# Choosing two experts per token in 17 VectorE steps, with the sum of the two shares taken by ScalarE and GpSimd, and one choice for the last pair

## The chip, the cores and the metric

The kernel runs on the 8 NeuronCores of one Trainium2 chip. Each core takes 8 of the 64 images, and no core talks to another. The metric is the device time in microseconds of the slowest core. On a core, TensorE multiplies matrices, VectorE and ScalarE work on its results in PSUM and on SBUF, GpSimd works on SBUF alone, and SyncE issues the transfers. In the rows they are PE (PEld for its weight loads), DVE, ACT, POOL and SP. The engines run side by side and wait for each other by semaphores only.

## The reference, cut to what matters

```
x = x + conv_lstm(group_norm(x))           # diagonal recurrence over 63 anti-diagonals
t = tokens(x)                              # (64 images, 1024 tokens, 64 channels)
t = t + mamba(layer_norm(t), fwd) + mamba(layer_norm(t) reversed, bwd)
t = t + experts(layer_norm(t))

def experts(x):                            # 8 experts, the best 2 per token
    probs = softmax(x @ router_w + router_b)
    top_p, top_i = top_k(probs, 2)
    top_p = top_p / sum(top_p)             # the two shares
    return sum over the two of share * (x @ expert_w[e] + expert_b[e])
```

Two facts about the shares matter here. Dividing by the sum of the two makes the softmax's own sum cancel. With the best logit subtracted first, the best expert's exponential is 1 and the second's is exp(d), where d is the second logit less the best; the sum is then 1 + exp(d).

## The kernel before, in words

A core works on four pairs of images. First comes the recurrence of all eight images (the first fifth of the span), then for each pair a **front** and a **chunk stage**. A front computes the projections and convolutions of a pair in 40 numbered **fills**: TensorE writes fill j into one of four PSUM banks, and ScalarE or VectorE reads it out. Fills 0 to 3 are "bc", 4 to 11 "x", 12 to 19 "z", 20 to 27 "e" (decay exponentials), 28 to 31 "bt" and 32 to 39 "xt". TensorE may write fill j only when fill j - 4 has been read (a z fill that begins a couple waits for fill j - 3).

Between the fills of the second, third and fourth front stands the end of the pair before: output projection, second layer norm, router, choice of experts, expert products. The table `SCHED` gives for each such step the number of the fill behind which an engine puts it; each engine has its own number for its own part of a step. The engines take their instructions strictly in this order, so an engine that waits for a step holds up the fills that stand behind it. The last pair has no front after it: its end is written out by hand in functions named `late`, in halves of 512 tokens, and nothing runs beside it.

The steps that the change touches, with the lines of the profile:

- **Second norm.** VectorE adds the projected output (L1449), takes the mean (L1328, L1330), centres (L1334); ScalarE squares (L993, `act_norm_square`); VectorE sums the squares (L1338); GpSimd takes the root (L1714, L1716); VectorE scales (L1353); TensorE transposes (L528, `turn_experts`, behind fill 20); ScalarE copies (L1082, `copy_normed`); TensorE forms the logits (L651, L652, `route`, 8 couples of a bias product and a router product).
- **Choice** (`select`, L1473 to L1495). Twenty-one VectorE steps, each waiting for the one before: the best expert by maximum, mask and rank, then the second (12 steps); the exponentials, which ScalarE makes beside it (L1086), times the mask; sum of the shares, reciprocal, division; and three bf16 parts of the share with two remainders. In the last pair it runs twice, on 64 columns a half, with L1176 as ScalarE's part.
- **Shares.** TensorE transposes the parts (L661; last pair L799), ScalarE copies them (L1091; L1179), TensorE spreads each share over its expert's rows (L670; L791), VectorE multiplies the tokens (L1506; L1608), TensorE sums over the experts (L686; L812). The last pair also adds the tokens themselves (L785) and the experts' biases (L805) by matmul.

## Time and profile before

| what | us |
|---|---|
| median of 3 runs (642.51, 647.92, 664.80) | 647.92 |
| the profiled execution | 642.33 |
| its span on the slowest core, core 3 | 640.5 |
| spans of the other cores | 631.4 to 639.0 |
| busy on core 3: TensorE, VectorE, ScalarE, GpSimd | 523.8, 416.7, 331.8, 257.3 |

Busy time is a sum over stages that have different limits, so it tells little about a step. TensorE is busy for 82% of the span, and on the chain of waits that ended last it holds 56%, VectorE 21%, ScalarE 13%. Each text below names a time from the start of core 3's span unless it names another core. The pair whose front begins near 358 us serves as the example; the fronts 119.5 us earlier and later repeat it.

### The profile page before, as it was taken

The page shows a single profiled execution, that of the slowest core. Times are in us where ns is not written, and L with a number is a line of the kernel's source. Part 1 is how long each engine was busy: PE and PEld are TensorE (multiplying, and loading weights), DVE is VectorE, ACT ScalarE, POOL GpSimd, SP SyncE. Part 2 cuts the span into 40 slices and gives each one's busy share as a digit, 9 for nine tenths or more (in the row PEclk, how much of TensorE's full clock was granted, in tenths as well). Part 3 has the DMA queues.
Part 4 walks back from the last instruction along what each step waited for, and adds up shares of the span by engine and source line. Part 5 has one row for each costly group of instructions (what it writes and reads, how often), then busy time and mean ns, then how long its engine had stood idle before and what let it go on. Part 6 is the DMA issues. An engine that isn't in the chain of part 4 may idle for free.

```text
span 640.5 us, 18754 instructions; the slowest of 8 cores (631.4 to 640.5 us)
## 1 busy us (share of the span) xinstructions
PE 523.8 (82%) x7912; PEld 323.0 (50%) x7912; DVE 416.7 (65%) x858; ACT 331.8 (52%) x738; POOL 257.3 (40%) x365
## 2 busy tenths in 40 slices
PE   0069999728978989979898996998989899899487
PEld 0057776612346763345486432646752354585251
DVE  0648778634645855867768486875955867765674
ACT  0065555456564669482355875614669481357400
POOL 0114555400537860422388207207950522497000
PEclk9999999857995979989878999796979969889759
DMA  8300001110600100620110032201000620100021
GB/s 221 110 3 5 4 5 37 59 46 0 132 0 2 37 3 0 132 65 1 35 36 3 1 69 63 67 2 35 3 3 1 131 66 1 35 4 4 3 64 33
DMA packets 10572, 24.33 MB, mean 38 GB/s; under 512 B 2524, under 2 KB 5752, under 8 KB 9464
## 3 DMA queue, kind: packets, MB, share of 16 engines
q1 hardware_dynamic: 8952, 21.58, 13.8%
q10 hardware_dynamic: 1536, 1.55, 1.0%
q8 instruction: 62, 1.02, 0.7%
q14 instruction: 22, 0.18, 0.1%
HBM read 6.87 MB, written 3.67 MB: 16 GB/s over the span
## 4 chain that ended last, share of the span: by engine, by line
PE 56%; DVE 21%; ACT 13%; issue 4%; POOL 2%; ACTq 2%; DMA 1%; DVEq 0%; POOLq 0%
PE ps L479 9%; PE ps L583 7%; PE ps L861 5%; PE ps L876 5%; PE ps L605 4%; DVE sb_work L1627 4%; PE ps L686 3%; PE ps L528 3%; PE ps L578 3%; PE ps L594 3%; PE ps L885 2%; PE ps L670 2%; ACT sb_work L1012 2%; DVE sb_work L1422 2%; DVE sb_work L1334 2%
## 5 line engine op out<-in xcount | busy, mean ns | idle before, releaser
L1206 ACT ACTIVATE sb_work<-ps 128x512 f32<-128x512 f32 x128 | 71.4, 599 | 63.3 <-PE ps L848 63.2
L1627 DVE TENSOR_TENSOR sb_work<-sb_work,ps 128x512 f32<-128x512 f32 x96 | 61.5, 682 | 45.9 <-ACT sb_work L1211 32.7
L479 PE MATMUL ps<-sb_work 64*64 64x128 f32 (+31 forms) x2536 | 82.6, 268 | 4.1 <-issue 2.0
L1708 POOL TENSOR_TENSOR sb_work<-sb_work,sb_hdelta 128x512 bf16<-128x512 f32 x32 | 37.3, 1200 | 113.4 <-DVE sb_work L1389 113.4
L479 PEld LDWEIGHTS ps<-sb_work 64*64 64x64 f32 x2536 | 67.3, 142 | 14.4 <-DVE sb_work L1310 10.3
L1743 POOL TENSOR_TENSOR sb_work<-sb_work 128x256 f32<-128x256 f32 x56 | 43.8, 801 | 46.0 <-DVE sb_work L1422 46.0
L861 PE MATMUL ps<-sb_work 32*128 32x128 f32 x256 | 54.3, 341 | 6.5 <-DVE sb_work L1627 6.2
L583 PE MATMUL ps<-sb_work,sb_wc 128*128 128x512 f32 x128 | 57.3, 598 | 0.0
L1751 POOL TENSOR_TENSOR sb_work<-sb_work 128x512 f32<-128x512 f32 x32 | 40.6, 1267 | 34.2 <-ACT sb_work L1206 34.1
L1769 POOL TENSOR_TENSOR sb_work<-sb_work 128x256 f32<-128x256 f32 x64 | 48.2, 773 | 8.1 <-DVE sb_work L1654 8.0
L861 PEld LDWEIGHTS ps<-sb_work 32*128 32x128 f32 x256 | 40.9, 224 | 18.4 <-PE ps L861 8.2
L1690 POOL TENSOR_TENSOR sb_work<-sb_work 128x128 f32<-128x128 f32 (+30 forms) x62 | 24.6, 397 | 61.5 <-ACT sb_work L988 35.0
L876 PE MATMUL ps<-sb_work 128*32 128x128 f32 x1024 | 45.2, 326 | 0.6 <-DVE sb_work L1654 0.3
L1316 DVE TENSOR_TENSOR ps<-ps,sb_work 64x128 f32<-64x128 f32 (+30 forms) x124 | 33.4, 269 | 14.3 <-ACT sb_work L988 9.9
L1035 ACT ACTIVATE sb_work<-ps,sb_cols 128x512 f32<-128x512 f32 x48 | 31.5, 685 | 18.5 <-PE ps L583 16.7
L583 PEld LDWEIGHTS ps<-sb_work,sb_wc 128*128 128x128 f32 x128 | 23.4, 189 | 31.6 <-issue 30.9
L1722 POOL TENSOR_TENSOR sb_work<-sb_work 128x1024 f32<-128x1024 f32 x8 | 18.7, 2359 | 51.3 <-DVE sb_work L1418 51.3
L1506 DVE TENSOR_TENSOR sb_work<-sb_work,ps 128x512 f32<-128x512 f32 x48 | 30.8, 684 | 12.2 <-PE ps L670 11.9
L876 PEld LDWEIGHTS ps<-sb_work 128*32 128x32 f32 x1024 | 32.2, 129 | 10.4 <-issue 5.0
L528 PE MATMUL ps<-sb_ident,sb_work 128*128 128x128 f32 x120 | 25.2, 361 | 13.9 <-DVE sb_work L1353 10.2
L982 ACT ACTIVATE ps<-ps 128x128 f32<-128x128 f32 (+31 forms) x63 | 14.8, 236 | 40.3 <-PE ps L479 40.2
L1654 DVE SCALAR_TENSOR_TENSOR sb_work<-sb_work,sb_cols,ps 128x256 f32<-128x256 f32 x64 | 28.2, 476 | 9.8 <-PE ps L885 9.8
(218 smaller groups left out, 1083.4 us busy)
## 6 DMA issues: line engine op xcount, KB each, us to landing
sb_work<-sb_work SPq DMA_DIRECT2D x44, 256.0 KB, 4.7
sb_work<-t_scratch SPq DMA_DIRECT2D x3, 512.0 KB, 4.1
out<-sb_work SPq DMA_DIRECT2D x6, 256.0 KB, 3.4
sb_work<-in_x SPq DMA_DIRECT2D x4, 256.0 KB, 8.0
sb_work<-in_x ACTq DMA_DIRECT2D x4, 256.0 KB, 6.8
sb_work<-sb_work SPq DMA_DIRECT2D x8, 128.0 KB, 2.4
t_scratch<-sb_work SPq DMA_DIRECT2D x1, 768.0 KB, 4.1
sb_reset<-in_reset SPq DMA_DIRECT2D x1, 512.0 KB, 8.0
```

What stands on the lines that cost most here:

```text
L479: ins = mm(to(h), w[rows, m], rhs[rows], start=start, stop=stop, skip_group_check=True, tile_position=(C * h, C * (h ^ GATE_AT[g][2])))
L528: t = nc.tensor.transpose(dst[:, Q * (k % KH):Q * (k % KH + 1)], src[:, Q * k:Q * k + Q], ident[:])
L583: ins = mm(o, wc[:, e, jj, 0:DI], xs[:, a:a + HALF], start=jj == 0, stop=jj == 1)
L861: ins = mm(ps[:, 4, Q * q:Q * q + Q], BCS[p0:p0 + 32, b, Q * c:Q * c + Q], C4[p0:p0 + 32, q, Q * c:Q * c + Q], start=True, stop=True, tile ...
L876: ins = mm(ps[hs, bank, ys], XDT[:, q, c, hs], LMS[k % 2][:, q, h, :], start=q % 2 == 0, stop=k == 0, skip_group_check=True, tile_position ...
L1206: do(LMS[k % 2][:, q, :, :], ps[:, q, :].rearrange("p (h t) -> p h t", h=HEADS), ACT.Exp, bias=0.0).then_inc(exp_done.sem, 1)
L1316: tt(ig[mine], gate(GATE_I, n, h, N), GG[par][other, 0:N], ALU.mult).then_inc(ig_done, 1)
L1627: tt(LM[:, q, :, :], LM[:, q, :, :], ps[:, 4, Q * q:Q * q + Q].unsqueeze(1).to_broadcast([P, HEADS, Q]), ALU.mult).then_inc(m_done.sem, 1)
L1708: tt(V[:, k, :, :], W2[:, Q * k:Q * k + Q].unsqueeze(1).to_broadcast([P, HEADS, Q]), hdelta[:].unsqueeze(2).to_broadcast([P, HEADS, Q]), A ...
L1743: tt(hv(XDEC[:, k % 2, 2 * e:2 * e + 2, :]), hv(XDT[:, 2 * e:2 * e + 2, c, :]), ZT[:, c, 2 * e:2 * e + 2, HEADS:2 * HEADS].unsqueeze(3).to ...
L1751: tt(LM, LM, GS[k % 2].unsqueeze(1).to_broadcast([P, HEADS, Q]), ALU.mult).then_inc(mp_done.sem, 1)
L1769: tt(SZ[:, qs, cs], SZ[:, qs, cs], XC[:, qs, cs], ALU.mult).then_inc(yg_done.sem, 1)
```

## The change

Four things change.

1. In `select`, the sum of the two shares, the reciprocal and the division leave VectorE, and so does the last remainder's separate copy. ScalarE makes 1/(1 + exp(d)) from the difference d that VectorE has after step 7, as exp(-ln(1 + exp(d))): three activations on 16 columns. GpSimd multiplies the exponentials with it. VectorE masks the result, and writes the second remainder straight into the third bf16 part. It has 17 steps.
2. The last pair makes one choice for all 1024 tokens instead of one per half, when the logits of both halves are there (`LOGITS_AT` is one bank).
3. In the last pair TensorE therefore transposes both halves' shares before it spreads any.
4. ScalarE's square of the centred tokens, `act_norm_square`, goes from 9 to 13 in the table.

```diff
-    act_softplus=-1, act_square=-1, act_rms1=-1, act_rms0=2, act_u=8, act_norm_square=9, pool_root=8, dve_decayed_c=41,
+    act_softplus=-1, act_square=-1, act_rms1=-1, act_rms0=2, act_u=8, act_norm_square=13, pool_root=8, dve_decayed_c=41,
...
                 def shares_last(n):
                     u = HALVES[n]
-                    pe.wait_ge(selh_step[u], sel_step.per)
+                    await_(pe, sel_step, t, sel_step.per)
...
                 shares_last(0)
+                shares_last(1)
                 await_(pe, share_done, t, 1)
                 for i in range(NST):
                     spread_last(i)
                 biases_last(HALVES[0])
-                shares_last(1)
...
                 await_(act, sel_step, t, 2)
                 do(LG[1], LG[0], ACT.Exp, bias=0.0).then_inc(rt_exp.sem, 1)
+                await_(act, sel_step, t, 7)
+                do(LGS[:, 0, :], LGS[:, 2, :], ACT.Exp, bias=0.0).then_inc(rt_exp.sem, 1)
+                await_(act, rt_exp, t, 2)
+                do(LGS[:, 0, :], LGS[:, 0, :], ACT.Ln, bias=1.0).then_inc(rt_exp.sem, 1)
+                await_(act, rt_exp, t, 3)
+                do(LGS[:, 0, :], LGS[:, 0, :], ACT.Exp, scale=-1.0, bias=0.0).then_inc(rt_exp.sem, 1)
...
-                await_(dve, rt_exp, t, 1 if u is None else mine + 1)
+                await_(dve, rt_norm, t, 1)
                 then(tt(G[1], G[1], G[3], ALU.mult))
-                then(nc.vector.reduce_sum(LGS[:, 0, ns], G[1], axis=AX_X))
-                then(nc.vector.reciprocal(LGS[:, 0, ns], LGS[:, 0, ns]))
-                then(tt(G[1], G[1], wide(0), ALU.mult))
...
-                for m in range(SHARE_PARTS):
+                for m in range(SHARE_PARTS - 1):
                     then(cp(part(m), G[1]))
-                    if m < SHARE_PARTS - 1:
-                        then(tt(G[1], G[1], part(m), ALU.subtract))
+                    left = G[1] if m < SHARE_PARTS - 2 else part(m + 1)
+                    then(tt(left, G[1], part(m), ALU.subtract))
...
-                select(t, first)
-                select(t, second)
+                select(t, LOGITS_AT, 2)
...
+            def norm_shares(t):
+                await_(pool, rt_exp, t, 4)
+                tt(LG[1], LG[1], LGS[:, 0, :].unsqueeze(2).to_broadcast([P, 16, NE]), ALU.mult).then_inc(rt_norm.sem, 1)
```

GpSimd runs `norm_shares` in a front behind its root (L1716) and ahead of its part of the decayed "c" rows (L1722), and in the last pair as its last instruction.

On ScalarE, in a front: the row with sb_ucol is the step behind fill 8, the rows L1035 read fills 9 and on (x fills with sb_cols, z fills without), L993 is the square, L1082 the copies of the transposed tokens. Before:

```order
L1049 ACTIVATE sb_work<-sb_work,sb_ucol 128x1024
L1035 ACTIVATE sb_work<-ps,sb_cols 128x512
L993 ACTIVATE sb_work<-sb_work 128x1024
L1035 ACTIVATE sb_work<-ps,sb_cols 128x512 x2
L1035 ACTIVATE sb_work<-ps 128x512 x7
L1082 ACTIVATE sb_work<-ps 128x512 x2
```

and now, up to the added activations on 128x16:

```order
L1049 ACTIVATE sb_work<-sb_work,sb_ucol 128x1024
L1035 ACTIVATE sb_work<-ps,sb_cols 128x512 x3
L1035 ACTIVATE sb_work<-ps 128x512 x2
L993 ACTIVATE sb_work<-sb_work 128x1024
L1035 ACTIVATE sb_work<-ps 128x512 x5
L1082 ACTIVATE sb_work<-ps 128x512 x2
L1035 ACTIVATE sb_work<-ps 128x512
L1055 ACT_TABLE_LOAD
L1056 ACTIVATE sb_work<-sb_work 128x1024
L1039 ACTIVATE sb_work<-ps 128x512 x6
L1061 ACTIVATE sb_work<-ps 128x128 x2
L1086 ACTIVATE sb_work<-sb_work 128x128
```

The square now stands behind the reads of fills 9 to 13; before, it stood behind fill 9 alone. Behind L1086 come three activations on 128x16, and only then the reads of fills 26 and 27 (L1039) and of the bt fills (L1041).

On TensorE in the last pair, L785 adds the tokens, L799 transposes shares, L791 spreads them, L805 adds biases, L812 sums over experts. Before, and then now:

```order
L785 MATMUL ps<-sb_ident,sb_work 128x128 x8
L799 MATMUL ps<-sb_ident_bf,sb_shares 32x128 x16
L791 MATMUL ps<-sb_work,sb_share_of 128x512 x4
L805 MATMUL ps<-sb_work,sb_bpart 128x512 x3
L799 MATMUL ps<-sb_ident_bf,sb_shares 32x128 x16
L812 MATMUL ps<-sb_work,sb_expert 64x512 x2
```

```order
L785 MATMUL ps<-sb_ident,sb_work 128x128 x8
L799 MATMUL ps<-sb_ident_bf,sb_shares 32x128 x32
L791 MATMUL ps<-sb_work,sb_share_of 128x512 x4
L805 MATMUL ps<-sb_work,sb_bpart 128x512 x3
L812 MATMUL ps<-sb_work,sb_expert 64x512 x2
```

All 32 transposes of shares now stand ahead of the first spread.

## Rows read from the trace of the kernel before

**Rows 1.** Spans of the cores and their mean granted TensorE clock (share of full).

```profile
core 3: 640.5 us, clock 0.885
```

**Rows 2.** Chain that ended last, core 3, second front: start, us, engine and line.

```profile
385.24 0.45 PE ps L634 x4
...
397.19 1.22 DVE sb_work L1353
```

**Rows 3.** Timeline of TensorE, core 3, second front: start, us, instructions, [idle before <- releaser].

```profile
393.75 2.10 PE L586 MATMUL ps<-sb_work,sb_wz 64*128 64x512 f32 x8 [3.14 <-ACT sb_work L1035]
396.05 1.13 PE L586 MATMUL ps<-sb_work,sb_wz 64*128 64x512 f32 x4 [0.19 <-ACT sb_work L1035]
...
398.48 1.09 PE L528 MATMUL ps<-sb_ident,sb_work 128*128 128x128 f32 x8 [0.98 <-DVE sb_work L1353]
...
400.31 0.18 PE L651 MATMUL ps<-sb_biasrow,sb_ones_bf 128*128 128x16 bf16 x1 [0.53 <-ACT sb_work L1082]
...
402.46 1.01 PE L590 MATMUL ps<-sb_work,sb_sele 128*128 128x512 bf16 x2
```

**Rows 4.** Timeline of ScalarE, core 3, second front.

```profile
391.49 1.06 ACT L993 ACTIVATE sb_work<-sb_work 128x1024 f32<-128x1024 f32 x1 [5.52 <-DVE sb_work L1334]
...
394.91 2.06 ACT L1035 ACTIVATE sb_work<-ps 128x512 f32<-128x512 f32 x4 [0.24 <-PE ps L586]
...
407.21 0.30 ACT L1086 ACTIVATE sb_work<-sb_work 128x128 f32<-128x128 f32 x1
```

**Rows 5.** Timeline of TensorE, core 1, the stall in its second front.

```profile
386.64 5.49 PE L586 MATMUL ps<-sb_work,sb_wz 64*128 64x512 f32 x12 [3.13 <-ACT sb_work L1035]
```

**Rows 6.** Busy time by stretch, core 1: stretch, us, PE, PEld, DVE, ACT, POOL, granted clock, DMA, GB/s.

```profile
386.00:392.80 6.80, 6.16 (x15) 2.36 (x16) 3.37 (x4) 4.33 (x9) 3.38 (x3) 0.50 0.00 0
```

**Rows 7.** Timeline of VectorE, core 3, second front: first step of the choice, and thirteenth.

```profile
404.41 0.28 DVE L1473 TENSOR_REDUCE sb_work<-ps 128x16 f32<-128x128 f32 x1
...
408.29 0.29 DVE L1486 TENSOR_TENSOR sb_work<-sb_work 128x128 f32<-128x128 f32 x1
```

**Rows 8.** Groups of ScalarE by form, core 3: line, tiles, shapes, count | busy us, mean ns.

```profile
L998 ACT ACTIVATE sb_work<-sb_work,sb_cols 128x16 f32<-128x16 f32 x4 | 1.2, 310 | 0.0
```

**Rows 9.** Groups of GpSimd by form, core 3.

```profile
L1772 POOL TENSOR_TENSOR sb_work<-sb_work 128x128 f32<-128x128 f32 x24 | 9.7, 406 | 0.0
```

**Rows 10.** Timeline of TensorE, core 5, second front: the transposes of the shares.

```profile
409.50 0.63 PE L661 MATMUL ps<-sb_ident_bf,sb_shares 128*32 128x128 bf16 x32 [0.68 <-DVE sb_shares L1493]
```

**Rows 11.** Timeline of VectorE, core 3, last pair: first step of both choices, and their last.

```profile
609.58 0.23 DVE L1473 TENSOR_REDUCE sb_work<-ps 128x8 f32<-128x64 f32 x1 [3.02 <-PE ps L779]
...
619.97 0.20 DVE L1493 CAST sb_shares<-sb_work 128x64 bf16<-128x64 f32 x1
```

**Rows 12.** Timeline of TensorE, core 3, last pair.

```profile
605.41 2.32 PE L772 MATMUL ps<-sb_ident,sb_work 128*128 128x128 f32 x8 [6.17 <-DVE sb_work L1582]
...
607.60 0.59 PE L779 MATMUL ps<-sb_router,sb_work 128*128 128x16 f32 x2
...
610.77 0.59 PE L779 MATMUL ps<-sb_router,sb_work 128*128 128x16 f32 x2
...
614.91 0.62 PE L799 MATMUL ps<-sb_ident_bf,sb_shares 128*32 128x128 bf16 x16
616.24 1.89 PE L791 MATMUL ps<-sb_work,sb_share_of 128*128 128x512 bf16 x4 [0.71 <-ACT sb_work L1179]
...
621.54 1.98 PE L812 MATMUL ps<-sb_work,sb_expert 128*64 128x512 f32 x4 [0.70 <-DVE sb_work L1608]
...
624.41 1.98 PE L812 MATMUL ps<-sb_work,sb_expert 128*64 128x512 f32 x4
...
632.62 1.08 PE L812 MATMUL ps<-sb_work,sb_expert 128*64 128x512 f32 x4
...
634.17 1.08 PE L812 MATMUL ps<-sb_work,sb_expert 128*64 128x512 f32 x4
```

**Rows 13.** Busy time by stretch, core 3, last pair, with columns as in group 6.

```profile
600.50:627.30 26.80, 19.57 (x101) 11.15 (x101) 18.89 (x64) 5.04 (x12) 0.00 (x0) 0.50 0.17 40
```

More of the change, by code:

```diff
@@ L239, in build @@
         MEAN_AT, OUT_AT = {(0, 0): 5, (1, 1): 5, (0, 1): 0, (1, 0): 2}, {(0, 0): 5, (1, 1): 4, (0, 1): 1, (1, 0): 3}
-        TURN_AT, NORMED_AT, LOGITS_AT, SHARES_AT, SPREAD_AT = (4, 5), (2, 0), (3, 1), (2, 0), (4, 5, 0, 1)
+        TURN_AT, NORMED_AT, LOGITS_AT, SHARES_AT, SPREAD_AT = (4, 5), (2, 0), 3, (2, 0), (4, 5, 0, 1)
         tokens = lambda a: a.rearrange("p (n c) -> p n c", c=C)
@@ L295, in build @@
         x2_T, x2_done, rt_mm = signal("x2_T", 2), signal("x2_done", 2), signal("rt_mm", 1)
-        sel_step, rt_exp = signal("sel_step", 16 + 2 * SHARE_PARTS - 1), signal("rt_exp", 1)
+        sel_step, rt_exp, rt_norm = signal("sel_step", 13 + 2 * SHARE_PARTS - 2), signal("rt_exp", 4), signal("rt_norm", 1)
         hold_done = signal("hold_done", 1)
@@ L300, in build @@
         outs_done = signal("outs_done", 2)
-        lnh_step, lnh_act, selh_step, x2h_spread = ([sem(f"{n}{u}") for u in range(NU)] for n in ("lnh_step", "lnh_act", "selh_step", "x2h_spread"))
+        lnh_step, lnh_act, x2h_spread = ([sem(f"{n}{u}") for u in range(NU)] for n in ("lnh_step", "lnh_act", "x2h_spread"))
         UNITS_LAST = [(u, g, b) for u in HALVES for g in range(PAIRS) for b in range(2)]
@@ L776, in late @@
                     for k in range(KH * u, KH * u + KH):
-                        o = ps[:, LOGITS_AT[u], 2 * NE * (k % KH):2 * NE * (k % KH) + 2 * NE]
+                        o = ps[:, LOGITS_AT, 2 * NE * k:2 * NE * k + 2 * NE]
                         mm(o, ones_bf[:, 0:Q], biasrow[:], start=True, stop=False)
@@ L1172, in late @@
                     do(XN2T[:, HALF * u:HALF * u + HALF], ps[:, NORMED_AT[u], :], ACT.Copy).then_inc(x2_done.sem, 1)
-                for u in HALVES:
-                    ns = slice(8 * u, 8 * u + 8)
-                    act.wait_ge(selh_step[u], 2)
-                    do(LG[1][:, ns, :], LG[0][:, ns, :], ACT.Exp, bias=0.0).then_inc(rt_exp.sem, 1)
-                    n = HALVES.index(u)
+                route(t)
+                for n, u in enumerate(HALVES):
                     await_(act, share_mm, t, n + 1)
@@ L1450, in add_out, with select @@
                 await_(dve, o_add, t, 2)
-            def select(t, u=None):
+            def select(t, bank=6, ready=1):
                 step = [0]
-                N, n0 = (16, 0) if u is None else (8, 8 * u)
-                ns = slice(n0, n0 + N)
-                mine = None if u is None else HALVES.index(u)
+                N, ns, G = 16, slice(0, 16), LG
                 def then(ins):
                     step[0] += 1
-                    if u is None:
-                        ins.then_inc(sel_step.sem, 1)
-                        await_(dve, sel_step, t, step[0])
-                    else:
-                        ins.then_inc(selh_step[u], 1)
-                        dve.wait_ge(selh_step[u], step[0])
+                    ins.then_inc(sel_step.sem, 1)
+                    await_(dve, sel_step, t, step[0])
                 wide = lambda n: LGS[:, n, ns].unsqueeze(2).to_broadcast([P, N, NE])
                 ranks = rank[:].unsqueeze(1).to_broadcast([P, N, NE])
-                await_(dve, rt_mm, t, 1 if u is None else mine + 1)
-                logits = ps[:, 6 if u is None else LOGITS_AT[u], 0:N * NE].rearrange("p (n e) -> p n e", e=NE)
-                G = [a[:, ns, :] for a in LG]
+                await_(dve, rt_mm, t, ready)
+                logits = ps[:, bank, 0:N * NE].rearrange("p (n e) -> p n e", e=NE)
                 then(nc.vector.reduce_max(LGS[:, 0, ns], logits, axis=AX_X))
@@ L1727, in front @@
                     norm_root(before)
+                if before is not None:
+                    norm_shares(before)
                 decayed_c(t)
             def late(t):
-                pass
+                norm_shares(t)
             def chunks(t, before, behind):
```

## The prediction, made before the changed kernel ran

> **What bounds the kernel now.** I read four views, in this order. The spans of the cores: the time is that of core 3 [rows 1], 642.33 us for the whole execution against a span of 640.5 us, so 1.8 us lie outside. That execution is the kind I predict. It is at the low end of the three runs, 5.6 us under their median of 647.92, and the sum below is made against 642.33.
>
> Second, the chain of waits in a front. In the second front of core 3 it leaves TensorE when the projected output has been transposed (385.24 + 0.45), runs through the whole second norm on VectorE, ScalarE and GpSimd, and has its scaled tokens at 397.19 + 1.22 = 398.41 [rows 2]. The reader is to see that for those 12.7 us the fills are not what ends last; the norm is.
>
> Third, the timelines of TensorE and ScalarE there. ScalarE stands 5.52 us before the square [rows 4], since the square, put behind fill 9, waits for the centred tokens; TensorE runs out of banks at 393.75 - 3.14 = 390.61 and stands 3.14 us, then 0.19, then 0.98 before it transposes the scaled tokens at 398.48 [rows 3].
>
> Fourth, the last pair. Nothing runs beside it. VectorE's two choices are one unbroken row from 609.58 to 619.97 + 0.20 = 620.17 [rows 11], and TensorE goes there at half its clock, 0.50 granted or 1.2 GHz from 600.5 to 627.3 [rows 13], after a wait of 6.17 us [rows 12].
>
> **The change part by part.**
>
> *The square behind fill 13.* (The numbering starts at 0, so 13 in the table is fill 13, with fills 9 to 13 read first.) Four more reads, of fills 10 to 13, now stand ahead of it, in the 5.52 us that ScalarE idles. The last of these fills is ready at 390.61, where TensorE's stall begins, and its read takes about half a microsecond (four took 2.06 [rows 4]), so ScalarE is free again at about 391.2, before the square's 391.49. The norm is not late: cost 0. What does TensorE gain? It writes fills 14 to 20 early, without the 3.14 us stall. But its next work, the transposes, needs the scaled tokens at 398.41, and these don't move. The idle of 3.14 + 0.19 + 0.98 = 4.31 us [rows 3] therefore stays; it only gathers ahead of the transposes. I put some 0.8 us of it between fills, where ScalarE is in the square, and 3.5 us in one piece, up to 398.4. The direct gain is 0.
>
> What is late next is a matter of the clock. On core 1 the present stall of 3.13 us was followed by twelve z matmuls in 5.49 us [rows 5], at a granted clock of 0.50, 1.2 GHz, for 6.8 us [rows 6]. So a stall of this length can halve the clock. There, mostly fills with slack went slowly. If the clock falls out of the moved idle, the transposes and the router products run slowly, and the chain waits for both. The transposes take 1.09 us at the full clock [rows 3] and 2.32 at the low one [rows 12]: +1.23. Eight router couples take 402.46 - 400.31 = 2.15 us [rows 3]; at the low clock seven take 610.77 - 607.60 = 3.17, so eight 3.62 [rows 12]: +1.47. Together +2.7 us a front. Some is lost in slack, as the clock may fall in the middle of the transposes, and ScalarE has exponentials of two earlier fills to take before it needs a fill from behind the router. I take two thirds, **+1.8 us in each of three fronts, +5.4**. The bounds are 0 (clock doesn't fall, or the slack takes it) and 2.7.
>
> *Seventeen steps, in three fronts.* VectorE has four steps fewer. Twelve of its steps take 408.29 - 404.41 = 3.88 us, 0.32 each [rows 7], so it is free 1.3 us earlier unless it waits. ScalarE has three activations more, at 0.31 us each at most [rows 8], 0.93 us, and they stand ahead of its reads of fills 26 and 27 and of the bt fills, from which TensorE's next banks come. On core 5 TensorE waited 0.68 us for the choice before it transposed the shares [rows 10]; this wait goes, but the late banks cost up to 0.93 us. On core 3 TensorE came last, with nothing to gain. Bounds are -0.7 and +0.9 us a front; these two nearly cancel, and I take +0.1, **+0.3 in all**. GpSimd's multiplication, 0.41 us [rows 9], falls into an idle stretch of GpSimd; only its decayed rows are queued behind it, and they wait for a VectorE step behind the choice anyway.
>
> *One choice in the last pair.* It can start only with all logits, 610.77 + 0.59 = 611.36 [rows 12], instead of 609.58. Twelve steps end 3.88 later, at 615.24. The sum's way round: step 7 ends 2.26 us after the start, three activations 0.93, GpSimd 0.41, in all 3.60, so it is 0.28 us earlier than step 12 and hidden. Five steps more at 0.32 end at 616.85 instead of 620.17: VectorE saves 3.3 us.
>
> Not all of it arrives. From the shares' transposes to the first spread it is 616.24 - 614.91 = 1.33 us [rows 12], so the spreads start at 618.2. Four spreads take 1.89 and three bias products, as wide, about 1.42 at the low clock, and the first expert sum follows at 621.5, where it was before, 621.54. At the full clock both halve, and it follows at 619.85. The gain is 0 or 1.7 us by the clock alone. Then the sums: a step of sum and two spreads takes 624.41 - 621.54 = 2.87 us low and 634.17 - 632.62 = 1.55 full. Two such steps ran low, so a clock that returns before the sums gives 2 x 1.32 = 2.6 us more. The bounds are 0 and 4.3. TensorE's work now comes in one piece after the choice, where it was broken by waits of 0.71 and 0.70 us [rows 12], so I take a value nearer the top, **-2.7 us**.
>
> At 0.28 us the cover of GpSimd's product is thin. The Trainium skill (SBUF — State Buffer, "Who interferes with whom") says that VectorE instructions with two SBUF inputs contend with GpSimd instructions that read SBUF, and that the loser is blocked for the whole of the other. By that the product could wait for one step, 0.3 us by the steps' length, and the sum would be 645.4. No row here shows this pair of instructions.
>
> **Sum.** 642.33 + 5.4 + 0.3 - 2.7 = 645.3, so I forecast **645 us**, no change that can be told: a measurement of this kernel tells about 2%, 13 us, from no change.
>
> **The rivals.**
>
> *The clock doesn't charge for the moved idle.* The total idle is the same as now, and where it falls today it often costs nothing. Then only the last pair counts: 642.33 - 2.7 = 639.6, and 638 where the fronts also gain half a microsecond each, as core 5 allows. For it: the present stall costs core 3 nothing in its second front. Against it: the idle gets longer in one piece, and the work behind it has no slack.
>
> *The choice gets no shorter where it counts.* The change doesn't do what it says: VectorE waits at step 13 for the product, or the clock is low through spreads and biases, and the gain is the lower bound, 0; in the fronts slack takes the rest. 642.
>
> *Slower: the low clock lasts into the expert sums of the fronts.* The place is the eight steps of spreads and sums behind the choice, which run at 1.55 us each at the full clock; at the low one each costs 1.32 us more. If the clock falls before the transposes, the sparse router products follow, and the clock stays down until TensorE has been busy again for a while. Two low steps in each of three fronts add 7.9 us, with the 5.7 above and nothing gained in the last pair: 655.9, over 2% slower. That is the point from which it decides; three steps make 660. Against it: behind the choice TensorE has long unbroken work now.
>
> **The numbers.** The forecast has a chance of 0.48 (641 to 650, its bounds of 0 and 2.7 us a front and of the last pair); the first rival 0.32, at 638 to 640; the second 0.13, 641 to 643; the third 0.07. The range is 637 to 653: it leaves out the third rival and the outer bounds, some 0.15. Faster by over 2% would need 629.5, which only all lower bounds together come near (642.3 - 4.3 - 2.1 = 635.9): 0.03. Slower by over 2% is the third rival: 0.07. Within 2%: 0.90.
>
> **What would show it.** In the changed profile the square should start some 5.8 us after the projected output is transposed, as now (391.49 against 385.69). TensorE's idle before z fills should go, and an idle of about 3.5 us stand before the transposes of the scaled tokens. Their eight should take over 1.5 us and the router products over 3 on most cores; at 1.1 and 2.2 the first rival holds. VectorE should wait for nothing inside the last choice, which should take about 5.5 us from the last logits, and the first expert sum should come 8.5 to 10.2 us after these. If the fronts' sums run at 2.9 us a step, the third rival holds. The forecast is wrong if the square is late by more than half a microsecond, as then the whole norm moves with it.

## The result, and the profile after

The changed kernel takes 650.92 us (median of 20 runs, 645.48 to 669.41) where the kernel before took 644.12 (20 runs beside it). The ratio is **1.0093, 95% interval [1.0065, 1.0121]**: slower by about 6 us. The forecast was 645 us and no change that can be told; the range of 637 to 653 holds 650.92, but the interval is clear of 1. Ratios here are of undisturbed runs alone, so they can differ from the quotient of the medians.

The profiled execution took 653.35 us against 642.33 before. Its spans, the slowest core and the fastest, against [rows 1]:

```profile
core 2: 651.5 us, clock 0.869
...
core 6: 635.7 us, clock 0.892
```

TensorE in a front (timeline of core 7, second front: start, us, instructions, [idle before <- releaser]), against [rows 3]:

```profile
402.61 1.13 PE L586 MATMUL ps<-sb_work,sb_wz 64*128 64x512 f32 x4 [0.31 <-ACT sb_work L1035]
404.53 1.13 PE L586 MATMUL ps<-sb_work,sb_wz 64*128 64x512 f32 x4 [0.79 <-ACT sb_work L1035]
405.59 0.39 PE L590 MATMUL ps<-sb_work,sb_sele 128*128 128x512 bf16 x1
409.43 1.97 PE L528 MATMUL ps<-sb_ident,sb_work 128*128 128x128 f32 x8 [3.45 <-DVE sb_work L1357]
...
412.09 0.19 PE L651 MATMUL ps<-sb_biasrow,sb_ones_bf 128*128 128x16 bf16 x1 [0.26 <-ACT sb_work L1082]
...
415.31 0.59 PE L652 MATMUL ps<-sb_router,sb_work 128*128 128x16 f32 x2
...
424.21 0.63 PE L661 MATMUL ps<-sb_ident_bf,sb_shares 128*32 128x128 bf16 x32
```

Granted TensorE clock over the transposes and the router products, now on core 7 and before on core 3 (busy times by stretch, columns as in [rows 6]):

```profile
409.40:415.90 6.50, 6.21 (x34) 5.47 (x35) 4.06 (x4) 5.00 (x7) 0.00 (x0) 0.50 0.41 87
```

```profile
398.50:402.50 4.00, 3.48 (x34) 3.09 (x35) 3.02 (x3) 3.24 (x5) 0.00 (x0) 0.96 0.30 63
```

The stall of 3.14 us between z fills is gone. In its place TensorE stands 3.45 us in one piece ahead of the eight transposes, which take 1.97 us instead of 1.09. The router products run from 412.09 to 415.31 + 0.59 = 415.90, 3.81 us instead of 2.15 (3.76 from the first L652 on; that is the number given below). They do so at half clock, 0.50; before, it was 0.96. VectorE's first addition and ScalarE's square there (timelines of both):

```profile
396.61 1.28 DVE L1453 TENSOR_TENSOR sb_work<-sb_work,ps 128x512 f32<-128x512 f32 x2 [1.59 <-PE ps L634]
...
402.44 1.06 ACT L993 ACTIVATE sb_work<-sb_work 128x1024 f32<-128x1024 f32 x1
```

The square starts 402.44 - 396.61 = 5.83 us behind the addition; before, 391.49 [rows 4] less 385.79 on core 3, 5.70. So it is not late in this front, but what follows it is: the shares are transposed at 424.21, 27.60 us behind the addition.

The choice itself got no shorter in the fronts. VectorE stands inside it for GpSimd's product (same front, VectorE's thirteenth step):

```profile
421.44 0.29 DVE L1484 TENSOR_TENSOR sb_work<-sb_work 128x128 f32<-128x128 f32 x1 [1.47 <-POOL sb_work L1715]
```

It waits 0.78 to 1.47 us there in all 24 fronts, and the 17 steps take 6.1 to 6.8 us where the 21 took 6.55. ScalarE starts the exponentials for the sum only at 419.95, behind copies (L1061) that had waited for TensorE. In this front the wait cost nothing: TensorE transposes the shares without idle before, so its own work came last.

Some chunk stages lose more. Core 2 has one at half clock (busy time by stretch, columns as in [rows 6]) of a length that no chunk stage of the second and third pair of the kernel before has (20.5 us in all; the longest there is 13.7); it begins 460.8 - 385.96 = 75 us behind the addition of that front:

```profile
460.80:480.80 20.00, 20.00 (x355) 16.37 (x355) 12.98 (x23) 10.84 (x22) 11.14 (x17) 0.50 0.01 3
```

In the last pair, the timelines of VectorE, GpSimd and TensorE on core 2, against [rows 11] and [rows 12]:

```profile
625.85 0.29 DVE L1470 TENSOR_REDUCE sb_work<-ps 128x16 f32<-128x128 f32 x1 [4.83 <-PE ps L779]
...
628.91 0.41 POOL L1715 TENSOR_TENSOR sb_work<-sb_work 128x128 f32<-128x128 f32 x1 [21.53 <-ACT sb_work L1093]
629.09 0.37 DVE L1480 TENSOR_TENSOR sb_work<-sb_work 128x128 f32<-128x128 f32 x1
629.50 0.29 DVE L1481 TENSOR_TENSOR sb_work<-sb_work 128x128 f32<-128x128 f32 x1
629.82 0.29 DVE L1484 TENSOR_TENSOR sb_work<-sb_work 128x128 f32<-128x128 f32 x1
...
631.00 0.29 DVE L1491 TENSOR_TENSOR sb_shares<-sb_work,sb_shares 128x128 bf16<-128x128 f32 x1
...
631.34 1.04 PE L799 MATMUL ps<-sb_ident_bf,sb_shares 128*32 128x128 bf16 x32 [1.93 <-DVE sb_shares L1491]
...
635.25 1.08 PE L812 MATMUL ps<-sb_work,sb_expert 128*64 128x512 f32 x4
```

The one choice runs from 625.85 to 631.29, 5.44 us, and waits for nothing inside: GpSimd's product ends at 629.32, half a microsecond before the masking step at 629.82. Measured from the end of the last scaling step, the kernel ended 31.3 to 34.05 us later before and 29.6 to 31.9 now, 2.3 us less on average.

### The profile page after: what moved, and what is told of

Its sections match the earlier page's. It is cut to its first block, busy times and chain, and to the rows that moved or that the text cites. A ratio compares the mean times of both kernels' runs of the same rounds, so it can differ in the third digit from the quotient of the medians.

```text
span 651.5 us, 18719 instructions; the slowest of 8 cores (635.7 to 651.5 us)
## 1 busy us (share of the span) xinstructions
PE 528.9 (81%) x7901; PEld 330.1 (51%) x7912; DVE 409.8 (63%) x821; ACT 333.7 (51%) x749; POOL 258.0 (40%) x369
## 3 DMA queue, kind: packets, MB, share of 16 engines
q1 hardware_dynamic: 8952, 21.58, 13.7%
## 4 chain that ended last, share of the span: by engine, by line
PE 60%; DVE 17%; ACT 12%; issue 5%; POOL 2%; ACTq 2%; DMA 1%; DVEq 0%; POOLq 0%
PE ps L583 9%; PE ps L479 9%; PE ps L861 5%; PE ps L876 4%; PE ps L605 4%; PE ps L528 4%; DVE sb_work L1622 3%; PE ps L578 3%; PE ps L686 3%; PE ps L885 3%; PE ps L594 2%; ACT sb_work L1012 2%; PE ps L670 2%; DVE sb_work L1426 2%; PE ps L652 2%
## 5 line engine op out<-in xcount | busy, mean ns | idle before, releaser
L479 PEld LDWEIGHTS ps<-sb_work 64*64 64x64 f32 x2536 | 67.4, 142 | 13.9 <-DVE sb_work L1314 10.3
L583 PE MATMUL ps<-sb_work,sb_wc 128*128 128x512 f32 x128 | 61.8, 636 | 0.0
L1035 ACT ACTIVATE sb_work<-ps,sb_cols 128x512 f32<-128x512 f32 x48 | 31.9, 686 | 32.0 <-PE ps L583 29.8
L528 PE MATMUL ps<-sb_ident,sb_work 128*128 128x128 f32 x120 | 26.8, 381 | 23.1 <-DVE sb_work L1357 19.1
L1320 DVE TENSOR_TENSOR ps<-ps,sb_work 64x128 f32<-64x128 f32 (+30 forms) x124 | 33.4, 269 | 13.7 <-ACT sb_work L988 9.2
L583 PEld LDWEIGHTS ps<-sb_work,sb_wc 128*128 128x128 f32 x128 | 24.8, 200 | 34.0 <-issue 33.2
L885 PE MATMUL ps<-sb_work 32*32 32x128 f32 x896 | 35.2, 301 | 0.0
```

The lines of the kernel that those rows point to most:

```text
L479: ins = mm(to(h), w[rows, m], rhs[rows], start=start, stop=stop, skip_group_check=True, tile_position=(C * h, C * (h ^ GATE_AT[g][2])))
L528: t = nc.tensor.transpose(dst[:, Q * (k % KH):Q * (k % KH + 1)], src[:, Q * k:Q * k + Q], ident[:])
L583: ins = mm(o, wc[:, e, jj, 0:DI], xs[:, a:a + HALF], start=jj == 0, stop=jj == 1)
L885: ins = mm(ps[hs, bank, ys], ST[hs, q, :], ED[hs, q, Q * c:Q * c + Q], start=False, stop=True, skip_group_check=True, tile_position=(32 * ...
```

## The experiments

The theory is that the square's place costs, and that it does so through TensorE's clock; its rivals are named in the expectations. Each ratio is to runs of the kernel before on the same chip, beside the kernels tried with it: four groups of runs, in the order told (four, four, four and two kernels).

**The square back behind fill 9, the rest as changed.**

```diff
-act_norm_square=13
+act_norm_square=9
```

> The changed kernel with one number put back: the square stands behind fill 9 again (act_norm_square=9); the 17 steps, the sum on ScalarE and GpSimd and the one choice in the last pair stay. Theory A (the moved square gathers TensorE's idle ahead of the transposes, the clock halves there, and transposes and router products go slowly): the fronts are as before the change, eight transposes 1.1 us, router products 2.1 us, and 25.2 to 25.9 us from the norm's first addition to the shares' transposes; the last pair keeps its 2.3 us; ratio to before 0.994 to 0.998, some 641 us. Theory B (the fronts lose because three more activations stand ahead of ScalarE's reads and GpSimd's product ahead of VectorE): the shares' transposes stay at 27 us or more, ratio 1.005 to 1.012.

Measured: 637.2 us, ratio 0.9921 [0.9899, 0.9943]. The front of core 0 (timeline of TensorE) is the old one:

```profile
386.87 4.38 PE L586 MATMUL ps<-sb_work,sb_wz 64*128 64x512 f32 x12 [3.13 <-ACT sb_work L1035]
...
391.60 1.09 PE L528 MATMUL ps<-sb_ident,sb_work 128*128 128x128 f32 x8
...
395.21 0.37 PE L652 MATMUL ps<-sb_router,sb_work 128*128 128x16 f32 x2
...
404.59 0.63 PE L661 MATMUL ps<-sb_ident_bf,sb_shares 128*32 128x128 bf16 x32
```

The stall is back, the transposes take 1.09 us, and the shares are transposed at 404.59, 25.68 us behind the addition at 378.91. One number undone turns the change from a loss into a gain, as A says; the gain is a little over A's range. VectorE's wait inside the choice is 0.45 us at most here, and the choice takes 5.4 to 5.8 us.

**The square alone, in the kernel before.**

```diff
-act_norm_square=9
+act_norm_square=13
```

> The kernel before with one number changed: the square behind fill 13 (act_norm_square=13), the choice as it was with its 21 steps. Theory A: each front loses its 2.3 us and the chunk stage a long slow stretch now and then, and no gain in the last pair sets anything against it: ratio to before 1.011 to 1.015, some 652 us, router products 3.7 us in most fronts. Theory B: nothing of the loss is here, ratio 0.998 to 1.002, router products 2.1 us.

Measured: 648.53 us, ratio 1.0105 [1.0083, 1.0128]; B falls. The idle, the slow transposes and the late shares come with the square alone (TensorE of core 0, second front, whose addition starts at 386.61, so the shares come 27.52 us behind it):

```profile
399.43 1.97 PE L528 MATMUL ps<-sb_ident,sb_work 128*128 128x128 f32 x8 [3.45 <-DVE sb_work L1353]
...
414.13 0.63 PE L661 MATMUL ps<-sb_ident_bf,sb_shares 128*32 128x128 bf16 x32
```

**The changed kernel, with TensorE kept busy where it stood.** Fourteen matmuls of 512 columns into a bank that nothing reads, ahead of the wait for the scaled tokens (sele holds constants, ps bank 7 is free there):

```diff
 def turn_experts(t):
+    await_(pe, o_mul, t, 4)
+    warm(7, 14)
     await_(pe, ln_step[1], t, 5)
...
+def warm(bank, n):
+    for _ in range(n):
+        mm(ps[:, bank, :], ident_bf[:], sele[:].rearrange("p q m -> p (q m)"), start=True, stop=True, ...)
```

> The changed kernel with work added for nothing: ahead of its wait for the scaled tokens TensorE runs 14 bf16 matmuls of 512 columns into a free bank, some 3.1 us at the full clock, in the idle of 3.45 us. Theory A (it is the clock): eight transposes 1.1 us, router products 2.1 to 2.3, the shares' transposes 25.2 to 25.9 us behind the norm's first addition, and the kernel gets faster by added work: ratio to before 0.994 to 1.000. Theory C (it is the order: fills that come early leave TensorE late for another reason): the shares' transposes stay at 27 us or come later by the added work, ratio 1.009 to 1.02.

Measured: 635.53 us, ratio 0.9914 [0.9881, 0.9948]. On core 0 (TensorE, L642 is the added work):

```profile
393.62 3.19 PE L642 MATMUL ps<-sb_sele,sb_ident_bf 128*128 128x512 bf16 x14
397.24 1.09 PE L528 MATMUL ps<-sb_ident,sb_work 128*128 128x128 f32 x8 [0.43 <-DVE sb_work L1364]
```

and the granted clock from the transposes through the router products there:

```profile
397.20:401.50 4.30, 3.73 (x35) 3.02 (x35) 3.09 (x3) 3.47 (x5) 0.00 (x0) 1.00 0.29 62
```

The transposes wait for the same VectorE step as in the changed kernel, 12.8 us behind the addition, and then take 1.09 us, at the full clock; so they do in all 24 fronts. Work that computes nothing made the kernel faster, again by a little more than A's range. The wait was free; what it did to the clock was not. C falls.

**One choice of the old 21 steps in the last pair, nothing else.**

```diff
-    select(t, first)
-    select(t, second)
+    select(t, LOGITS_AT, 2)
```

> The kernel before with one choice for all 1024 tokens in the last pair, but of 21 steps as before the change; nothing else moves. By step lengths the choice takes 21 x 0.325 = 6.8 us from the last logits and ends some 2.0 us before the two halves did, and the first multiplication follows 1.4 to 2.1 us later, as the shares' transposes, copy and spread stand between: 13.0 to 13.7 us behind the norm against 13.64. Theory D (the gain of the last pair is VectorE's steps): 0 to 0.6 us gained, ratio 0.999 to 1.001. Theory E (the gain is TensorE's clock, since its work stands in one piece behind the one choice): the end comes 1.5 us or more earlier behind the norm though the first multiplication doesn't, ratio 0.996 to 0.998.

Measured: 639.56 us, ratio 0.9965 [0.9945, 0.9985]. Measured from the last scaling step, the choice ends 11.4 us later instead of 13.6, and yet the first expert sum comes at 15.7 to 15.9 us instead of 15.0. The end is at 32.0 to 33.1 instead of 31.3 to 34.05, as from the first sum on it takes 16.3 to 17.2 us instead of 16.3 to 19.1: fewer sums at the low clock, which speaks for E. But this is half a microsecond on average, and the ratio stands for 2.2; the other part lies in loops that are 1 us shorter, which this edit doesn't touch. E's own mark, an end 1.5 us earlier, was not reached either. So E is favoured, not shown. With 17 steps the choice ends at 10.3 us and the first sum is at 13.3 to 14.7.

**The changed kernel again.**

> The changed kernel once more, unedited. Its first profile showed stretches at a granted clock of 0.81 in the x fills of all cores, and in 8 of 24 fronts a square up to 1.2 us late; no other profile of this case has them. Theory A (the square's place costs by what it does to the clock behind it, and these stretches are an accident of one execution): no stretch at 0.81, the square at 5.8 us in all fronts, transposes of the scaled tokens 1.4 to 2.0 us, router products 3.76, shares transposed 27 to 27.7 us behind the norm's first addition; ratio 1.003 to 1.010. Rival G (late squares belong to the change): they come back in several fronts, and fronts with them are 1 us longer; ratio 1.008 to 1.013.

Measured: 655.63 us, ratio 1.0021 [0.9986, 1.0056], on a chip where the kernel before took 655.33. Neither theory holds whole. The 0.81 stretches came back, 129 to 136 us of them on each core, so they are no accident; but the late square came only in the first of the three fronts, which lies in such a stretch. In the other 16 fronts the square starts at 5.83 us; the router products take 3.76 in all 24. The late square does belong to the change, as G says: its transposes start 13.9 us behind the addition in those stretches, while in e7_warm_tail, below, with the square behind fill 9, they start at 12.3 to 12.5 in the fronts at 0.81.

**The square behind fill 11.**

```diff
-act_norm_square=13
+act_norm_square=11
```

> The changed kernel with the square behind fill 11: two fills fewer are read ahead of it, so TensorE's idle should be split, some 2 us between z fills and some 2 us ahead of the transposes, instead of 3.45 in one piece. Theory A1 (the length of the one piece decides): the clock stays up, transposes 1.09 us and router products 2.1 to 2.3 as with the square behind fill 9, and as no stall of 3.13 us is left among the z fills either, 632 to 638 us, ratio 0.985 to 0.995. Rival F (any idle right ahead of the sparse router products lets the clock fall): transposes over 1.4, router products over 3, the time within 3 us of the kernel with the square behind fill 13, ratio 1.003 or more.

Measured: 654.58 us, ratio 1.0015 [0.9975, 1.0055], on the same chip. The idle is split as expected (TensorE of core 2, second front):

```profile
404.51 2.10 PE L586 MATMUL ps<-sb_work,sb_wz 64*128 64x512 f32 x8 [2.09 <-ACT sb_work L1035]
...
409.41 1.81 PE L528 MATMUL ps<-sb_ident,sb_work 128*128 128x128 f32 x8 [2.48 <-DVE sb_work L1357]
...
415.13 0.59 PE L652 MATMUL ps<-sb_router,sb_work 128*128 128x16 f32 x2
```

2.09 and 2.48 us instead of 3.45 in one piece, and the transposes are slow here all the same, 1.81 us. Over all fronts they take more than 1.4 us in 11 of 24, the router products more than 3 in 23. A1 falls: splitting the idle does not keep the clock up. F is right on the router products and within its 3 us of the kernel with the square behind fill 13, though below its ratio of 1.003. That the sparse work behind the idle decides is then the likelier reading, but it is not shown: no run put dense work behind the same idle at this place.

**Added work in the last pair** (square behind fill 9).

```diff
+warm(1, 12)    # ahead of the transposes of the scaled tokens
...
+warm(1, 14)    # ahead of the shares' transposes
```

> The version with the square behind fill 9, and in the last pair 12 added matmuls of 512 columns in TensorE's 6.17 us of idle ahead of the transposes (L772 there) and 14 ahead of the shares' transposes; their results are not used. Theory A (TensorE's low clock is what is left on the tail's path, in the transposes, router products, share transposes and spreads): the last logits come 2.8 to 3.2 us behind the last scale instead of 4.80, the first expert sum at 10.5 to 12 instead of 14.3, the end at 27 to 28.5 instead of 30.6; 2 to 3.5 us gained over the version with the square behind fill 9, ratio 0.987 to 0.989. Rival H (the added work comes too late or runs slowly itself and stands in the way): transposes start late, the end at 30 or more, ratio 0.992 or above.

Measured: 651.05 us, ratio 0.9944 [0.9905, 0.9983], on the slower chip. It has no base on that chip to be set against, so the trace decides (TensorE of core 6, L642 the added work):

```profile
591.51 2.54 PE L642 MATMUL ps<-sb_sele,sb_ident_bf 128*128 128x512 bf16 x11
597.63 0.66 PE L778 MATMUL ps<-sb_ident,sb_work 128*128 128x128 f32 x4 [3.58 <-DVE sb_work L1585]
...
607.40 3.50 PE L642 MATMUL ps<-sb_sele,sb_ident_bf 128*128 128x512 bf16 x13 [0.22 <-issue]
610.84 0.63 PE L805 MATMUL ps<-sb_ident_bf,sb_shares 128*32 128x128 bf16 x32
```

The first piece ended too early: 3.58 us of idle were left, and the clock fell behind them (0.53 granted from 597.6 to 607.0). The second piece stood in the way. The shares were ready 10.27 us behind the last scaling step and their transposes waited for added work. Rival H holds; the end came at 30 to 31.7 us, where e1_square9 has 30.5 to 31.9.

**All three places.** As e7_warm_tail, and:

```diff
+if before is not None and j == 13:    # behind fill 13 of a front
+    await_(pe, o_mul, before, 4)
+    warm(7, 10)
...
+warm(5, 8)                            # ahead of the second chunk's masks
```

> The kernel before this one (added matmuls in the tail), with 10 more matmuls of 512 columns behind fill 13 of each later front, in the stall of 3.13 us, and 8 ahead of the second chunk's masks at the start of each chunk stage, where TensorE waits 1.8 us and the clock then falls for 6.8 us or more. Theory A (the low clock costs also in the chunk stage, 1 to 3 us of each of four): no low stretch 47 to 54 us behind the norm's first addition, loops of 112 to 114 us instead of 114.6 to 117.5; 622 to 630 us, ratio 0.965 to 0.982. Rival I (what binds at the start of the chunk stage is VectorE and ScalarE, or the added work delays the masks): loops as before or 1 us longer, ratio 0.986 to 0.992.

Measured: 644.04 us, ratio 0.984 [0.9783, 0.9896], on the slower chip: between the two theories. The low stretch at the start of the chunk stage goes, but on the two cores without 0.81 stretches the loops are 115.5 to 117.3 us, no shorter than the 114.7 to 117.4 of e7_warm_tail. Three edits in one told too little, so the next four take them apart, on a chip where the kernel before took 642.15.

**The base again**, the square behind fill 9:

> The changed kernel with the square behind fill 9 once more, as the base of the three that follow and to see whether its gain holds on another chip, where the runs of the kernel before took 655 us and most cores went some 140 us at a granted clock of 0.81. Theory A: transposes of the scaled tokens 1.09 us, router products 2.1 to 2.4 in all fronts at full clock, the tail 2 to 2.5 us shorter than before; ratio 0.989 to 0.997. Rival J (the gain on the first chip was chance in which cores got long low stretches): ratio 0.998 to 1.002.

Measured: 639.53 us, ratio 0.9947 [0.993, 0.9964]. The gain of e1_square9 holds on another chip; rival J falls.

**More in the last pair's first gap, less in the second** (26 and 8):

> As e9_square9, with 26 added matmuls of 512 columns (5.7 us at the full clock) in the last pair's 6.17 us of idle, where 12 left 3.58 us open and the clock fell again, and 8 instead of 14 ahead of the shares' transposes, which 14 at the low clock delayed by 1.7 us. Theory A (held busy, TensorE keeps its clock through the router products and spreads): last logits 2.9 to 3.6 us behind the last scale instead of 4.80, first expert sum 11 to 12.5 instead of 14.4, 2 to 3 us less than e9_square9, ratio 0.004 lower. Rival H (the sparse router products lose the clock however busy TensorE was before): logits at 4.3 to 4.8, the time within 1 us of e9_square9 or above it.

Measured: 635.69 us, ratio 0.99 [0.987, 0.993]. TensorE of core 0:

```profile
593.05 5.56 PE L642 MATMUL ps<-sb_sele,sb_ident_bf 128*128 128x512 bf16 x25
599.17 0.66 PE L778 MATMUL ps<-sb_ident,sb_work 128*128 128x128 f32 x4 [0.56 <-DVE sb_work L1585]
...
602.64 0.37 PE L785 MATMUL ps<-sb_router,sb_work 128*128 128x16 f32 x2
...
608.54 0.63 PE L805 MATMUL ps<-sb_ident_bf,sb_shares 128*32 128x128 bf16 x32 [1.92 <-DVE sb_shares L1498]
...
611.51 1.08 PE L818 MATMUL ps<-sb_work,sb_expert 128*64 128x512 f32 x4 [0.18 <-DVE sb_work L1610]
```

The busy times by stretch there, first of e9_square9 on its core 0 and then of this kernel on its core 0 (the granted clock is the third number from the end):

```profile
592.00:604.00 12.00, 9.08 (x48) 8.62 (x48) 6.55 (x21) 3.76 (x11) 0.13 (x1) 0.50 0.38 89
```

```profile
592.00:604.00 12.00, 10.49 (x71) 6.97 (x73) 8.76 (x22) 3.74 (x9) 0.00 (x0) 1.00 0.11 25
```

The logits come 2.7 us behind the last scaling step instead of 4.80, the end at 27.5 instead of 30.5 to 31.9. That is a little more than expected: the new choice had stood in a tail in which the low clock cost some 3.6 us (the end is at 31.2 on average in e9_square9).

**Only the stall in the front filled** (10 behind fill 13):

> As e9_square9, with 10 added matmuls of 512 columns behind fill 13 of each later front, in the stall of 3.13 us that the change was to remove. Theory K (that stall lowers the clock of the z fills in part of the fronts, 7.6 to 11 us behind the norm's first addition, and now and then delays the transposes by 1.1 us): these low stretches go, the transposes start at 12.7 us in all fronts at full clock, 0 to 2 us gained over e9_square9. Rival L (z fills have slack, and the added work shows nowhere): within 1 us of e9_square9, loops of 114.6 to 117.5 us as there.

Measured: 638.59 us, ratio 0.9936 [0.9918, 0.9953]. The low stretches 7 to 11 us behind the addition, in 13 of 24 fronts of e9_square9, are gone, and the transposes start at 12.7 us in all 24. The time is that of e9_square9 within both intervals. K is right on the mechanism and L on the price: the stall of 3.13 us that the change set out to remove was nearly free.

**Only the start of the chunk stage filled** (8 ahead of the second masks):

> As e9_square9, with 8 added matmuls of 512 columns ahead of the second chunk's masks in each chunk stage, where TensorE waits 1.8 us and a low stretch of 6.8 to 13.7 us begins. Theory M (that low stretch costs 1 to 3 us of each of four chunk stages): the low stretch at 47 to 54 us behind the norm's first addition goes, loops 1 to 3 us shorter, ratio 0.006 to 0.018 under e9_square9. Rival I (VectorE and ScalarE bind there): loops as in e9_square9, within 2 us of its time.

Measured: 640.26 us (median of six), ratio 0.9831 [0.9813, 0.9849], which rests on three runs of 631.1 to 632.5 us. The added work on core 1 (timeline of TensorE), and the granted clock at this place on core 0:

```profile
430.30 1.90 PE L642 MATMUL ps<-sb_sele,sb_ident_bf 128*128 128x512 bf16 x8
432.20 0.28 PE L846 MATMUL ps<-sb_mask,sb_ident_bf 32*32 32x128 bf16 x16
```

```profile
425.00:432.00 7.00, 6.30 (x70) 3.66 (x69) 6.68 (x9) 2.94 (x6) 3.56 (x3) 1.00 0.30 77
```

In e1_square9, core 0, the same place ran at half clock:

```profile
427.60:434.20 6.60, 6.09 (x115) 5.05 (x116) 3.62 (x8) 2.34 (x5) 3.85 (x5) 0.50 0.15 31
```

The shortest loops got no shorter. What went are the long ones: none of 16 is over 117.4 us, where e9_square9 has four of 119.5. As the time is that of the slowest core, that counts in full. On average a loop is 0.4 us shorter, and the last part, with the fourth chunk stage, 1.9. M holds in the sum, though not loop by loop.

**The changed kernel a third time, and both places together.**

> The changed kernel a third time, unedited. Two measurements of it differ: 1.0093 [1.0065, 1.0121], and 1.0021 [0.9986, 1.0056] on a chip on which the runs of the kernel before took 655 us and most cores went some 130 us at a granted clock of 0.81. Theory A (the change costs 2.0 to 2.4 us in each of three fronts, gives 2.3 us in the last pair, and the chunk stages behind slow fronts lose a few more; the 0.81 stretches on the other chip hid it): where the kernel before takes 640 to 646 us and no stretch at 0.81 appears, transposes of 1.4 to 2.0 us, router products of 3.76, the square at 5.83 us in all fronts, ratio 1.004 to 1.011. Rival N (the first +0.9% came from the 0.81 stretches of that session): without them 0.999 to 1.003.

Measured: 661.46 us, ratio 1.0148 [1.0104, 1.0192], on a third chip where the kernel before took 653.53. The 0.81 stretches were there on cores 0 to 5 and absent on 6 and 7 (busy times by stretch in the first front, core 0 and then core 6):

```profile
268.00:280.00 12.00, 12.00 (x30) 5.65 (x29) 7.79 (x10) 4.64 (x7) 6.54 (x7) 0.81 0.66 143
```

```profile
260.00:269.00 9.00, 9.00 (x24) 4.05 (x23) 7.74 (x10) 5.84 (x9) 1.01 (x2) 1.00 0.73 157
```

On cores 6 and 7 all six fronts have router products of 3.76 us and shares at 27.2 to 27.6 us. So the fronts' price does not need the 0.81 stretches, and e2_only_square, whose profile has none, lost 1.05%. Both speak against N; but no trace of the changed kernel is free of such stretches on every core, so N is not excluded outright. The expectation was tied to a chip without them, which this was not, so the size there rests on e2_only_square and the first measurement.

> As e10_hold_tail (square behind fill 9, 26 and 8 added matmuls in the last pair), with the 8 added ahead of the second chunk's masks of e12_chunk. If the two gains stand in different stages they add up: last logits 2.7 us behind the last scale, the end at 27.5, no loop over 117.5 us; ratio 0.976 to 0.982. If one uses up the other (the long low stretches of the last chunk stage are the same in both): 0.982 to 0.990.

Measured: 638.78 us, ratio 0.9765 [0.9734, 0.9797], beside 653.53. The gains add up, within the interval: 0.9947 less 0.0047 and 0.0116 is 0.978. The mark of no loop over 117.5 us holds on the two cores without 0.81 stretches; on the others the first loop takes up to 120.1. This kernel, with the square behind fill 9, the new choice and 34 added matmuls in the last pair and 8 in each chunk stage, has the lowest ratio of all.

## Why the prediction was wrong, point by point

Mean times in us. The first column is from the norm's first addition to the shares' transposes, over the fronts without 0.81 stretches; the second from one front's addition to the next one's, over the same fronts; the third from the last addition to the end and the longest loop are over all cores. For the changed kernel 12 of 24 fronts are left; the other four have no such stretch.

| kernel | to the shares | one front to the next | last part | longest loop |
|---|---|---|---|---|
| before | 25.47 | 117.82 | 133.81 | 120.6 |
| e2_only_square | 27.20 | 120.39 | 136.37 | 125.5 |
| after | 27.44 | 121.22 | 134.18 | 127.2 |
| e1_square9 | 25.50 | 116.19 | 131.42 | 119.5 |
| e3_busy | 25.61 | 116.85 | 131.11 | 119.6 |

- **The square is not late, cost 0: right only without 0.81 stretches.** There it moved by 0.13 us. In 9 of the 24 fronts of the first profile, all in stretches at 0.81, it was 0.5 to 1.2 us late. By the prediction's own sign that is a miss: there the whole norm moved with it, and the shares came 27.6 to 28.7 us behind the addition. The rows it was made from had no such stretch.
- **4.31 us of idle gather to 3.5 ahead of the transposes: right**, 3.45.
- **The clock falls there: right**, to a granted 0.50 to 0.55 over transposes and router products in all 24 fronts, and e3_busy shows that this carries the loss.
- **+1.8 us in each of three fronts, +5.4: the step that failed, by its size.** Up to the shares the estimate was near, +1.73 us with the square alone and +1.97 in the changed kernel. But the term stopped there. Over the whole of two loops and the last part the square alone costs 2 x 2.57 + 2.56 = 7.7 us. These are means over the cores, against one profile of the kernel before; against the loops of e4_one_choice, whose fronts are the same, the two loops cost 7.1 us and not 5.1, so the size is uncertain by some 2 us. The rest of the loss lies behind the shares, in chunk stages: 2 of 16 loops of e2_only_square and 4 of 16 of the changed kernel are longer than 125 us, each with a stretch of 20.5 us at half clock that begins 75 us behind the addition. In 16 loops each of the kernel before, e1, e3, e4 and e9 to e12 none is over 121. On the slowest core such a stretch is nearly the whole loss: core 6 of e2_only_square is 6.6 us longer than core 3 before, and the loop with the stretch is 6.0 us longer. I had looked behind the router only at the expert sums, for the third rival; these ran at the full clock.
- **17 steps, +0.1 a front: near in size, but VectorE was not free earlier.** The forecast had it free 1.3 us earlier unless it waits; it waits 0.78 to 1.47 us for GpSimd's product in every front, the sign that the second rival named. In the time this shows little. At the full clock nothing (25.50 and 25.49 us in e1 and e9 against 25.47); behind a slow front some 0.24 us (27.44 against 27.20), where ScalarE's three activations, 0.21 to 0.22 us each, stand ahead of its reads; that these are the cause was not tested.
- **The last pair, -2.7 us: near.** The last part is 2.4 us shorter in e1 and 2.7 in e9. The choice took 5.44 us for about 5.5, and the first expert sum came 8.5 to 9.9 us behind the last logits for 8.5 to 10.2. Of the 2.3 us, 0.7 came by the first sum and 1.6 behind it, where the sums ran faster.
- **GpSimd's product hidden by 0.28 us: right in the last pair**, by 0.50; in the fronts, where the prediction hid it in GpSimd's idle time alone, VectorE waited for it. In the last pair the step beside it took 0.37 us instead of 0.29. The Trainium skill (SBUF — State Buffer, "Who interferes with whom") calls the shared port pair an exclusive lock; here 0.23 us of GpSimd's instruction were left when VectorE's began, and VectorE lost 0.08, so the trace shows no wait for the whole rest.
- **A measurement tells 2% from no change: too coarse.** Half-widths were 0.2 to 0.6%, so 0.9% showed clearly.

With these sizes the prediction's own sum is 642.3 + 7.7 + 3 x 0.24 - 2.5 = 648.2, +0.9%, which is the ratio that was measured first. So close a match is partly luck, as means over cores stand for the slowest core. What stays open: why only some chunk stages fall into the long half-clock stretch, and why three measurements of one kernel give 1.0093, 1.0021 and 1.0148. The chips differ by 11 to 13 us in the kernel before and in their 0.81 stretches; the kernel before has no trace with such stretches, so how the two mix was not seen. Nor is it settled why loops are 1.0 to 1.6 us shorter in e1, e3, e4 and e9 than in the one profile of before.

## What to carry to other kernels

A wait that costs nothing where it stands can cost where it is moved to: ask what runs behind it, dense work with slack or sparse work on the chain, and follow the slower clock to the end of the loop, not to the next join. When all cores must end, price the longest stretch that any of them can fall into, not the mean. Where TensorE has to wait ahead of critical work, matmuls that compute nothing can be worth more than the wait's removal, if they end just before the data comes; a few too many stand in the way, and too few leave the clock to fall.

## What the runs showed of the hardware

- Matmuls that compute nothing made the kernel faster: 0.9831 against 0.9947 for 8 in each chunk stage, where TensorE stood for 1.8 us, and 0.99 against 0.9947 for 34 in the last pair.
